# The sum over states by fp32 transposes, u by GpSimd and ScalarE, five state buffers

## The edit

VectorE's step u is gone. GpSimd's product (upool) comes first and ScalarE copies it to the PSUM bank that dbu reads. The sum over the states is no longer a product with the identity of 448 or 336 columns: each unit is four fp32 transposes, one for each image, with the state as the stationary operand, and they accumulate in the PSUM bank with time on the partitions. After a chunk's 16 units ScalarE copies the sum to SBUF (yt), four transposes turn it back into another bank (yback), and ysum reads that. STBUF goes from 6 to 5. The order tables of all streams differ as well; they are left out here.

```diff
--- before.py
+++ after.py
@@ -47,7 +47,7 @@
 CU, KU, QU = 128 // N, 4, 4
 ROWS = 4
 NB = N // ROWS
-XBUF, STBUF, RATES = 4, 6, 3
+XBUF, STBUF, RATES = 4, 5, 3
 UBANK, YBANK = RATES, RATES + 1
 POOLED = (3, 9, 14)
 
@@ -128,7 +128,7 @@
 
 def scan_steps(s, c):
 
-    steps = [("u", s, c), ("upool", s, c)]
+    steps = [("upool", s, c), ("u", s, c)]
     for i in range(first_unit(s, c), last_unit(s, c) + 1):
         if i % UNITS < RATES:
             steps.append(("dAzero", s, i % UNITS))
@@ -140,7 +140,7 @@
         if s % 2 == 0:
             steps.append(("ext", i))
         steps += [("cmul", i), ("ssum", i)]
-    return steps + [("ysum", s, c), ("gated", s, c)] + [("glast", s, c)] * (s % 2)
+    return steps + [("yt", s, c), ("yback", s, c), ("ysum", s, c), ("gated", s, c)] + [("glast", s, c)] * (s % 2)
 
 
 def back_steps(g, p):
@@ -168,48 +168,48 @@
 
 
 AT = dict(
...
 )
 
 
@@ -225,7 +225,7 @@
     x0tok=["x0ln"], x0tr=["x0turn"], k0=["k0copy"], v0=["v0gate"], gate=["gsig"], a=["amask"], b=["bmask"], trab=["arow", "brow"], m=["mm"],
     ratepick=["ratediag"], rategather=["rate0"], qtot=["qmean"], tok=["embed"], tr1=["turn1"], sc=["mask"], ao=["asum"], tr2=["turn2"], hid=["gelu"], fo=["h2"], tr3=["turn3"],
     inp=["tap", "conv"], tsm=["ts"], dtp=["soft"], ginp=["sg"],
-    op=["h3"], qt=["qturn"], q2t=["q2turn"], out=["o"])
+    op=["h3"], qt=["qturn"], q2t=["q2turn"], out=["o"], yback=["ysum"])
 
 
 TILED = ("tok", "fo", "op")
@@ -265,7 +265,7 @@
             elif name == "ssum":
                 s, c, n = unit(key[0])
                 if n == 0:
-                    use(("y", s, c), YBANK, [("ysum", s, c)])
+                    use(("y", s, c), YBANK, [("yt", s, c)])
             else:
                 old = ("x0tok", "x0tr", "k0", "v0", "gate", "a", "b", "trab", "m", "ratepick", "rategather", "qtot")
                 banks = SETUP_BANKS if name in old else ALL_BANKS if tables < at < begun or at > ended else SIDE_BANKS
@@ -386,11 +386,11 @@
 
         SLOT = GB * (LONG + 1)
         WIDE = GB * LONG
-        SSM_WORDS = 2 * IC * WIDE + 3 * IC * WIDE + 2 * WIDE + 2 * N * WIDE + STBUF * SLOT + UNITS * GB
+        SSM_WORDS = 2 * IC * WIDE + 3 * IC * WIDE + 2 * WIDE + GB * 128 + 2 * N * WIDE + STBUF * SLOT + UNITS * GB
         ssm_mem = sb("ssm_mem", [128, SSM_WORDS])
         cs = Carve(ssm_mem)
         hh, sg, yg = cs(128, [2, IC, WIDE]), cs(128, [IC, WIDE]), cs(128, [IC, WIDE])
-        us = cs(128, [WIDE])
+        us, yturn = cs(128, [WIDE]), cs(LONG, [GB, 128])
         dt, tsT = cs(128, [IC, WIDE]), cs(PROWS, [WIDE])
         bc, st, carry = cs(128, [2, N, WIDE]), cs(128, [STBUF, SLOT]), cs(128, [UNITS, GB])
         scratch = nc.dram_tensor("rows_scratch", (NS, 2 * N, WIDE), F32, kind="Internal").ap()
@@ -477,6 +477,7 @@
                             sp.wait_ge(*done("m", J - 2))
                             sp.wait_ge(*done("arow", J * NR - 1))
                             sp.wait_ge(*done("brow", J * NR - 1))
+                            sp.wait_ge(*done("rate0"))
                     if s:
                         for i in range(last_unit(s - 1, IC - 1) - N + ROWS * q + 1, last_unit(s - 1, IC - 1) - N + ROWS * (q + 1) + 1):
                             sp.wait_ge(*done("cmul" if which else product(i), i))
@@ -695,7 +696,18 @@
                     if n == 0:
                         ready("y", s, c)
                     pe.wait_ge(*done("cmul", i))
-                    pe.matmul(images(bank[:, YBANK, :], s), ident[:], carried(st[:, i % STBUF, :], s)[:, :, 1:], start=n == 0, stop=n == N - 1).then_inc(sems[name], 1)
+                    turned = bank[0:LEN[s % 2], YBANK, :].rearrange("t (b c) -> t b c", b=GB)
+                    for b in range(GB):
+                        mm = pe.matmul(turned[:, b, :], carried(st[:, i % STBUF, :], s)[:, b, 1:], ident[:], start=n == b == 0, stop=n == N - 1, is_transpose=True, skip_group_check=True)
+                    mm.then_inc(sems[name], 1)
+                elif name == "yback":
+
+                    s, c = key
+                    ready(name, s, c)
+                    pe.wait_ge(*done("yt", s, c))
+                    for b in range(GB):
+                        mm = pe.transpose(images(ps(name, s, c), s)[:, b, :], yturn[0:LEN[s % 2], b, :], ident[0:LEN[s % 2], 0:LEN[s % 2]])
+                    mm.then_inc(sems[name], 1)
                 elif name == "op":
                     g, p, j = key
                     a = PAIRS[p][0]
@@ -858,7 +870,6 @@
                     act.wait_ge(*done("dtp", s, c))
                     if s:
                         act.wait_ge(*done("exp", last_unit(s - 1, c)))
-                        act.wait_ge(*done("u", s - 1, c))
                         act.wait_ge(*done("upool", s - 1, c))
                     act.activation(dt[:, c, 0:width(s)], ps("dtp", s, c)[:, 0:width(s)], ACT.Softplus).then_inc(sems[name], 1)
                 elif name == "sg":
@@ -881,6 +892,20 @@
                         for w in emptied(name, i):
                             act.wait_ge(*w)
                     act.activation(carried(ps(name, i), s)[:, :, 1:], images(dt[:, c, :], s), ACT.Exp, scale=amat[:, c, n:n + 1]).then_inc(sems[name], 1)
+                elif name == "u":
+
+                    s, c = key
+                    act.wait_ge(*done("upool", s, c))
+                    for w in emptied(name, s, c):
+                        act.wait_ge(*w)
+                    act.activation(bank[:, UBANK, 0:width(s)], us[:, 0:width(s)], ACT.Copy).then_inc(sems[name], 1)
+                elif name == "yt":
+
+                    s, c = key
+                    act.wait_ge(*done("ssum", last_unit(s, c)))
+                    if s or c:
+                        act.wait_ge(*done("yback", *((s, c - 1) if c else (s - 1, IC - 1))))
+                    act.activation(yturn[0:LEN[s % 2]].rearrange("t b c -> t (b c)"), bank[0:LEN[s % 2], YBANK, :], ACT.Copy).then_inc(sems[name], 1)
                 elif name == "ext":
 
                     i, = key
@@ -1072,14 +1097,6 @@
                         else:
                             to, past = acc[:, :, HALO - m:], images(ps("inp", s, c), s)[:, :, 0:n - HALO + m]
                         dve.scalar_tensor_tensor(to, past, cw[:, c, m:m + 1], to, ALU.mult, ALU.add).then_inc(sems[name] if m == HALO - 1 else conv_step, 1)
-                elif name == "u":
-
-                    s, c = key
-                    dve.wait_ge(*done("dtlast" if s % 2 else "soft", s, c))
-                    dve.wait_ge(*done("silu", s, c))
-                    for w in emptied(name, s, c):
-                        dve.wait_ge(*w)
-                    dve.tensor_tensor(bank[:, UBANK, 0:width(s)], dt[:, c, 0:width(s)], hh[:, s % 2, c, 0:width(s)], ALU.mult).then_inc(sems[name], 1)
                 elif name == "dAzero":
 
                     s, b = key
@@ -1114,9 +1131,9 @@
                     dve.tensor_tensor_scan(st[:, i % STBUF, 0:n], bank[:, i % RATES, 0:n], st[:, i % STBUF, 0:n], 0.0, ALU.mult, ALU.add).then_inc(sems[name], 1)
                 elif name == "ysum":
                     s, c = key
-                    dve.wait_ge(*done("ssum", last_unit(s, c)))
+                    dve.wait_ge(*done("yback", s, c))
                     part = hh[:, s % 2, c, 0:width(s)]
-                    dve.scalar_tensor_tensor(part, part, cvec[:, 2, c:c + 1], bank[:, YBANK, 0:width(s)], ALU.mult, ALU.add).then_inc(sems[name], 1)
+                    dve.scalar_tensor_tensor(part, part, cvec[:, 2, c:c + 1], ps("yback", s, c)[:, 0:width(s)], ALU.mult, ALU.add).then_inc(sems[name], 1)
                 elif name == "h3":
                     g, p = key
                     a, b = PAIRS[p]
@@ -1245,6 +1262,7 @@
                     pool.wait_ge(*done("silu", s, c))
                     if s or c:
                         pool.wait_ge(*done("pdbu", first_unit(s, c) - N + POOLED[-1]))
+                        pool.wait_ge(*done("u", *((s, c - 1) if c else (s - 1, IC - 1))))
                     pool.tensor_tensor(us[:, 0:width(s)], dt[:, c, 0:width(s)], hh[:, s % 2, c, 0:width(s)], ALU.mult).then_inc(sems[name], 1)
                 elif name == "pdbu":
 
```

More of the change, by code:

```diff
@@ new lines @@
+    quant=[54, 64, 221, 229, 84, 96, 187, 196, 198, 199, 200, 201, 209, 226, 261, 264],
+    front00=[1, 2, 10, 15, 17, 18, 31, 32, 33, 49, 81, 117, 142, 144, 148, 151, 152, 153, 154, 155, 158, 166, 167, 171, 175, 172, 178, 174, 179, 180, 181, 191, 192, 194, 197, 207, 216, 217, 224],
+    back00=[1209, 1216, 1217, 1220, 1236, 1244, 1253, 1279, 1324, 1282, 1294, 1348, 1356, 1375, 1378, 1405, 1424, 1425, 1426, 1433, 1474, 1510, 1559, 1628, 1500, 1538, 1549, 1568, 1633, 1643, 1614, 1656, 1662, 1678, 1743, 1745, 1762, 1783, 1796, 1799, 2135],
@@ new lines @@
+    front01=[12, 13, 26, 36, 43, 45, 55, 58, 65, 68, 82, 143, 149, 150, 161, 162, 163, 164, 165, 168, 169, 173, 176, 177, 183, 182, 184, 185, 188, 189, 190, 202, 203, 204, 205, 208, 222, 227, 228],
```

(34 more changed lines are left out.)

46 lines of the change are left out of this document (4 added, 42 removed).

## What the kernel has to compute

```python
dA = jnp.exp(A[None, :, None, :] * dt[:, :, :, None])
dBu = dt[:, :, :, None] * Bm[:, None, :, :] * h[:, :, :, None]

def step(state, xs):
    dA_t, dBu_t, C_t = xs
    state = dA_t * state + dBu_t
    y = jnp.einsum('bin,bn->bi', state, C_t)
    return (state, y)
_, ys = jax.lax.scan(step, init, (dA.transpose(2, 0, 1, 3), dBu.transpose(2, 0, 1, 3), Cm.transpose(1, 0, 2)))
y = ys.transpose(1, 2, 0)
y = (y + h * D[None, :, None]) * silu(gate)
```

## Baseline

| what | value |
|---|---|
| time, three runs | 516.14, 517.2, 541.08 us (median 517.2) |
| time of the profiled execution | 513.44 us |
| its span, slowest core | 511.4 us |
| TensorE (PE) busy | 427.3 us, 84% |
| VectorE (DVE) busy | 422.4 us, 83% |
| GpSimd (POOL) busy | 336.1 us, 66% |
| ScalarE (ACT) busy | 333.8 us, 65% |
| mean granted TensorE clock, eight cores | 0.916 to 0.929 |

### Its profile

How to read it: one execution, slowest core, us unless ns; L and a number is a source line. 1 busy time by engine, 2 the same in 40 slices (tenths; PEclk the granted TensorE clock), 3 DMA queues, 4 the chain that set the end, 5 groups by cost and what they waited for, 6 DMA issues and landing times. The chain is left out here.

```text
span 511.4 us, 6914 instructions; the slowest of 8 cores (507.3 to 511.4 us)
## 1 busy us (share of the span) xinstructions
PE 427.3 (84%) x1941; PEld 294.7 (58%) x1941; DVE 422.4 (83%) x807; ACT 333.8 (65%) x716; POOL 336.1 (66%) x497
## 2 busy tenths in 40 slices
PE   2999999999999979998998997977677777767464
PEld 1899999779655646565555664643323434434333
DVE  0135644547999999999999999998999999999686
ACT  0225452567889778897969875568776977857261
POOL 0000032214577978999588788987787979978883
PEclk9999999999999999999999999897797689858956
DMA  7991110048800016810059500000870000000001
GB/s 206 264 226 40 56 54 1 1 116 236 310 1 1 5 54 137 209 34 1 1 155 256 170 2 1 0 1 16 234 169 17 1 1 13 1 2 13 20 0 47
DMA packets 18118, 39.28 MB, mean 77 GB/s; under 512 B 3633, under 2 KB 13521, under 8 KB 17986
## 3 DMA queue, kind: packets, MB, share of 16 engines
q1 hardware_dynamic: 16354, 38.65, 27.9%
q10 hardware_dynamic: 1728, 0.21, 0.5%
HBM read 37.45 MB, written 1.40 MB: 76 GB/s over the span
## 5 line engine op out<-in xcount | busy, mean ns | idle before, releaser
L1269 POOL TENSOR_TENSOR ssm_mem<-ssm_mem 128x448 f32<-128x448 f32 (+1 forms) x192 | 180.0, 954 | 38.0 <-ACT ssm_mem L889 24.5
L698 PE MATMUL bank<-ssm_mem,ident 128*128 128x448 f32 (+1 forms) x384 | 169.8, 559 | 33.5 <-POOL ssm_mem L1269 28.7
L1114 DVE TENSOR_TENSOR_SCAN ssm_mem<-bank,ssm_mem 128x452 f32<-128x452 f32 (+1 forms) x192 | 179.2, 960 | 1.9 <-ACT bank L883 1.8
L698 PEld LDWEIGHTS bank<-ssm_mem,ident 128*128 128x128 f32 x384 | 71.4, 209 | 98.4 <-POOL ssm_mem L1269 64.9
L883 ACT ACTIVATE bank<-ssm_mem,amat 128x448 f32<-128x448 f32 (+1 forms) x192 | 109.3, 581 | 21.8 <-DVE ssm_mem L1114 19.9
L1102 DVE TENSOR_TENSOR ssm_mem<-bank,ssm_mem 128x448 f32<-128x448 f32 (+1 forms) x156 | 81.5, 544 | 1.5 <-DMA ssm_mem<-rows_scratch 1.5
L1214 POOL TENSOR_TENSOR small<-small,nhalf 112x2 f32<-112x2 f32 (+1 forms) x24 | 18.1, 755 | 59.1 <-DVE small L1034 59.1
L1258 POOL TENSOR_TENSOR ssm_mem<-ssm_mem 128x448 f32<-128x448 f32 (+1 forms) x36 | 36.5, 1015 | 11.6 <-PE bank L698 9.5
L671 PE MATMUL bank<-xT,winp 96*128 96x448 f32 (+1 forms) x96 | 37.4, 516 | 5.6 <-DVE front_mem L1162 3.1
L883 ACT ACT_TABLE_LOAD x31 | 39.8, 1283 | 0.5
L642 PE MATMUL bank<-xT,wfi 96*128 96x224 f32 (+1 forms) x192 | 35.4, 334 | 2.9 <-ACT xT L816 2.9
(11 more groups left out here) (153 smaller groups left out, 729.7 us busy)
## 6 DMA issues: line engine op xcount, KB each, us to landing
ssm_mem<-rows_scratch SPq DMA_DIRECT2D x16, 896.0 KB, 11.3
ssm_mem<-rows_scratch SPq DMA_DIRECT2D x16, 672.0 KB, 6.5
front_mem<-in_xt SPq DMA_DIRECT2D x6, 672.0 KB, 7.3
out_tiles<-h SPq DMA_DIRECT2D x6, 168.0 KB, 2.1
ssm_mem<-in_q_in SPq DMA_DIRECT2D x1, 768.0 KB, 14.1
front_mem<-in_xt SPq DMA_DIRECT2D x2, 336.0 KB, 13.6
ssm_mem<-in_x0t SPq DMA_DIRECT2D x1, 588.0 KB, 6.5
wtok<-in_w_tok SPq DMA_DIRECT2D x1, 576.0 KB, 7.4
```

The lines of the kernel that those rows point to most:

```text
L698: pe.matmul(images(bank[:, YBANK, :], s), ident[:], carried(st[:, i % STBUF, :], s)[:, :, 1:], start=n == 0, stop=n == N - 1).then_inc(sem ...
L1114: dve.tensor_tensor_scan(st[:, i % STBUF, 0:n], bank[:, i % RATES, 0:n], st[:, i % STBUF, 0:n], 0.0, ALU.mult, ALU.add).then_inc(sems[name ...
L1269: pool.tensor_tensor(part, part, images(bc[:, 1, n, :], s), ALU.mult).then_inc(sems[name], 1)
```

## A guess before measuring

VectorE was taken to set the pace from about 120 to 440 us. Removing u saves 18.6 us and 5 us come back (4 for waits, 1 for buffers): 517.2 - 18.6 + 5 = 503.6, said as 503, between 494 and 515 us.

## Timing with the edit

Change in run time: +0.68%.

| | before | after |
|---|---|---|
| median of 20 executions | 516.43 us | 519.36 us |
| ratio of after to before | | 1.0068, 95% interval 1.0042 to 1.0094 |
| span of the slowest core, profiled execution | 511.4 us | 520.0 us |
| time of the profiled execution | 513.44 us | 522.29 us |
| VectorE busy, same core | 422.4 us | 413.5 us |

A forecast was written before the change was run, and what follows sets the result against it.

The forecast's parts named there:

- VectorE sets the pace in the scans: From about 120 to about 440 us VectorE is full, so a microsecond taken from it there shortens the kernel.
- u is worth the 18.6 us that it is booked with: In the scans: taking the twelve products u off VectorE saves their booked 10.4 and 8.2 us, together 18.6 us.
- a scan lies between: At chunk starts: dbu waits for ScalarE's copy and ysum comes later; a scan between limits this to 0.3 us per chunk, 4 us.
- TensorE's part: Each unit's sum on TensorE: four transposes, 1.04 us, replace two passes, 1.12 us; no change worth counting.
- Off the path: The unit's sum on TensorE, 1.04 us against 1.12 us, was claimed not to lie on the path that sets the time.
- The five buffers: Five state buffers instead of six shorten the slack of chain product, scan, multiply and sum, costing 1 us.
- The rival of 38 us: VectorE waits 0.2 us per unit for a buffer, 192 units, kernel 537 us; slower by over 2% had 0.09.

## Looking back

### Why the prediction was wrong

The forecast was 503 us, between 494 and 515, with 0.61 for faster by over 2%; the kernel took 519.4 us against 516.4 us. Two steps account for most of the gap: that taking u off VectorE is worth all that u is booked with, and that a scan hides the copies, so that they cost 4 us.

- **What bounds the kernel.** That VectorE sets the pace in the scans was right: it was busy 340.2 of 345.2 us between the first scan and the last.
- **The first step that failed: u is worth the 18.6 us that it is booked with.** With u left out after the first chunk and nothing in its place the kernel gained only 11.3 us (505.45 us). Of the 18.6 us, 0.8 us lies ahead of the first scan, where VectorE isn't full. The figure is that of the core where u took longest: in the mean of the eight cores the eleven others are booked with 16.7 us. They lengthened VectorE's busy time by 15.8 us, since its records overlap by 0.08 us each, and that time fell by 13.7 us. The other 2.1 us came back in other instructions, and new waits, a later first scan and a longer end took 3.0 us of the mean span. In the new order more comes back: the busy time fell by 9.6 us, and two groups that the change doesn't touch took 12.8 us more on core 2.
- **The second step that failed: a scan lies between, so 4 us for the copy of u and the later ysum together.** With u moved to ScalarE alone, and the rest as before, the kernel took 511.6 us, so the copy of u costs 6.6 us by itself: VectorE waits for the copy, and the scans' waits for exponentials went from 1.8 to 4.1 us. The hand-over of the sum (ScalarE's copy and the turn back) costs 18 us in the order of the kernel before (the old order): 0.988 of the time before with the transposes alone, 1.022 with the copy and the turn back as well, and 1.032 with the copy moved later. ysum's own wait for the turned sum was only 2.6 us (7.2 us with the later copy). Most of the waiting is elsewhere. The one bank of the sum must be emptied before the next chunk's first sum. If ScalarE waits to do it (15.5 us), the exponentials behind it come late and the scans wait 13.4 us; if the copy comes later, TensorE waits 17.5 us for the bank, and dbu 10.2 us for sums to free state buffers.
- **What was not priced: the new order.** With six buffers, the transposes and the hand-over in both, the new order took 517.0 us where the old one took 528.5 us. It takes VectorE's idle time in the scans from 30.9 to 10.0 us, and gives back 3.6 us in a later first scan and 4.7 us in instructions that last longer.
- **TensorE's part was mis-sized the other way.** I gave a unit 1.04 us of transposes against 1.12 us of products. A unit's matmuls overlap: the busy time fell from 169.8 to 127.4 us for 192 units, from 0.88 to 0.66 us for one. That is worth little: 0.988 of the time before with them, 0.991 without, and the intervals overlap. "Off the path" was right for the transposes and wrong for the sum.
- **The five buffers** were put at 1 us and cost 2 us (1.003 against 1.007 with six), and these intervals overlap. The rival of 38 us, a wait of 0.2 us in each of 192 units, did not come: VectorE waited 3.8 us in seven such waits.

The main cause of the measured outcome is in this chain of kernels, each with one thing more than the one above it, all told as the difference to the time before (ratio less one, of 516 us; a step is good to 2 to 3 us):

| kernel | to the time before | step |
|---|---|---|
| u left out after the first chunk | -11.3 us | -11.3 us |
| u computed by GpSimd and copied by ScalarE | -4.7 us | +6.6 us |
| the sum by transposes, nothing handed over | -6.3 us | -1.6 us |
| the sum copied and turned back | +11.6 us | +17.9 us |
| the new order | +1.5 us | -10.1 us |
| five buffers: the changed kernel | +3.5 us | +2.0 us |

So the move of u brings only 4.7 us, and the hand-over of the sum costs more than the new order wins back. The forecast had -18.6 us for u, +4 us for all that lies between and +1 us for the buffers. The measured steps are -11.3, +12.8 and +2.0 us, so u accounts for 7 of the 17 us of error and the copies, hand-over and order for 9. The step of the hand-over also holds a later ysum and the last layer's gains left out for room, and the last step puts the gains back.

What stays open: what the new order would cost or win with the sum by a product, as it was. The three kernels tried for the new order without a hand-over had TensorE wait 19 to 23 us for VectorE to empty the sum's bank, and cannot tell.

### What to carry to other kernels

On a full VectorE the booked time of an instruction is not what its removal brings, and neither is its shortest duration. Here eleven products with two SBUF operands were booked with 16.7 us, about 10 us of it waiting for GpSimd (an estimate from the 0.50 us of those that met no wait); at the shortest duration each they would be under 6 us, and without them the busy time fell by 13.7 us and the kernel's by 11.3 us. Little of the waiting passed on to others in the old order, and more in the new one, so leave the instruction out and measure, and take the mean of the cores and not the core where it took longest.

When an accumulation has one bank, the time in which it is emptied between two rounds can be on the path of everything that the buffers hold back, however idle the engine that empties it is. Price the place in that engine's queue on both sides (what it delays by waiting there, and who waits for it), before the engine's busy time.

### What the hardware showed that I had not expected

- A unit's four fp32 transposes with 128 columns followed one another fast enough to end in 0.65 us (the median of the 192 units on core 2 is 0.63 us), although each is booked with about 273 ns, and they accumulate in PSUM. The Trainium skill, "TensorE: Matmul & The Clock Gate", section "Part 4: PE-mode transpose", gives about 275 ns for one of 128x128 in bf16 in one kernel; here the median of fp32 ones, of 112 or 84 columns of weights, is 273 ns:

```profile
L701 PE MATMUL bank<-ident,ssm_mem x768: 270/273/462, 128.8 to 465.3; 128*112 128x128 f32 x96, 128*84 128x128 f32 x96
```

- The granted clock of TensorE fell with the transposes alone, from 0.92 to 0.89 in the mean of the eight cores, at less busy time (263 against 288 us of the same 336 us in the scans of core 2) and the same other work, and the kernel was no slower for it.
- The slowest of eight cores is further from the mean in the changed kernel: 517.3 against 513.1 us over 19 executions, where the kernel before has 513.9 against 511.1 us over 13 executions of a later set. By these sets 1.4 us of its loss is spread between the cores and not longer work.
